# Expert rows read back by token chunk inside the expert loop, and the last shared gate product placed ahead of it

**Profiler page.** How to read it: one execution, slowest core, us unless ns; L and a number is a source line. 1 busy time by engine, 2 the same in 40 slices (tenths; PEclk the granted TensorE clock), 3 DMA queues, 4 the chain that set the end, 5 groups by cost and what they waited for, 6 DMA issues and landing times. The chain is left out here.

```text
span 760.2 us, 10520 instructions
## 1 busy us (share of the span) xinstructions
PE 642.7 (85%) x3166; PEld 406.6 (53%) x3166; DVE 592.7 (78%) x1040; ACT 438.4 (58%) x790; POOL 475.6 (63%) x393
## 2 busy tenths in 40 slices
PE   7779778996599875578886999999999989799991
PEld 5333213351134310145444899989998964588860
DVE  6787889899998999998887777677797866444328
ACT  3576797697997888757673454545454331344420
POOL 4079689888998999999762333323444446156540
PEclk9899887998689985588999999999999999899997
DMA  7093244426144445844025843534342132445318
GB/s 190 22 215 71 61 97 111 111 63 152 26 102 100 112 111 127 231 110 105 11 83 146 254 141 116 184 120 144 120 142 93 47 112 84 129 152 161 113 39 296
DMA packets 61621, 91.35 MB, mean 120 GB/s; under 512 B 13589, under 2 KB 46552, under 8 KB 61566
## 3 DMA queue, kind: packets, MB, share of 16 engines
q1 hardware_dynamic: 52190, 76.19, 38.0%
q0 software_dynamic: 3936, 8.72, 3.1%
q10 hardware_dynamic: 5440, 5.77, 2.3%
HBM read 36.54 MB, written 22.62 MB: 78 GB/s over the span
## 5 line engine op out<-in xcount | busy, mean ns | idle before, releaser
L610 DVE TENSOR_TENSOR_SCAN h<-ps,hlast,b_in 128x512 f32<-128x512 f32 x256 | 306.3, 1261 | 9.5 <-ACT ps L501 8.3
L305 POOL TENSOR_TENSOR b_in<-rep,b_rep 128x1024 f32<-128x1024 f32 x126 | 294.4, 2359 | 28.9 <-DVE h L610 28.7
L501 ACT ACTIVATE ps<-rep,neg_a 128x512 f32<-128x512 f32 x256 | 171.3, 684 | 43.2 <-DVE h L610 42.4
L818 PE MATMUL ps<-h,pick 128*32 128x512 f32 x512 | 80.2, 705 | 39.7 <-DVE h L610 39.5
L651 PE MATMUL ps<-xnT,w_in 128*128 128x512 f32 x128 | 64.6, 653 | 9.9 <-ACT xnT L358 4.7
L1122 POOL DMA_INDIRECT rows_by_token<-yt,yrow x46 | 44.7, 972 | 43.7 <-issue 28.2
L1261 DVE TENSOR_TENSOR p_lo<-ps,p_hi 128x512 fp32r<-128x512 f32 x64 | 35.1, 592 | 36.1 <-ACT p_hi L1133 35.0
L1529 PE MATMUL ps<-v_hi,p_hi 128*128 128x256 f32 x208 | 59.9, 288 | 1.2 <-DVE x_res L1384 1.2
L818 PEld LDWEIGHTS ps<-h,pick 128*32 128x32 f32 x512 | 10.9, 115 | 91.5 <-DVE h L610 77.8
L1529 PE MATMUL ps<-v_lo,p_hi 128*128 128x256 f32 x208 | 58.4, 281 | 0.0
L1529 PE MATMUL ps<-v_hi,p_lo 128*128 128x256 f32 x208 | 58.2, 280 | 0.0
(11 more groups left out here) (269 smaller groups left out, 1372.1 us busy)
## 6 DMA issues: line engine op xcount, KB each, us to landing
rep<-dt_u SPq DMA_DIRECT2D x248, 128.0 KB, 2.4
mask_sb<-in_mask_BxSxS_ik_dram SPq DMA_DIRECT2D x16, 800.5 KB, 4.6
xt<-rows_by_block SPq DMA_DIRECT2D x23, 258.0 KB
rows_by_block<-pad SPq DMA_DIRECT2D x4, 1032.0 KB, 9.3
rows_by_token<-pad ACTq DMA_DIRECT2D x4, 1024.0 KB, 6.1
yb<-rows_by_token SPq DMA_DIRECT2D x4, 512.0 KB, 6.3
w_exp<-L_ffn_expert_gate_w_dram SPq DMA_DIRECT2D x15, 128.0 KB
w_exp<-n_L_ffn_expert_up_w_dram SPq DMA_DIRECT2D x15, 128.0 KB
```

The source lines that it names most:

```text
L305: pool.tensor_tensor(b_in[:, (t - 1) % NB:(t - 1) % NB + 2, :], u_rep[:, n % 2, j - 1:j + 1, :], b_rep[q % 2][:, g, :].unsqueeze(1).to_bro ...
L501: act.activation(psA[:, t % NDA, :], dt_rep[:, n % 2, j, :], ACT.Exp, scale=neg_a[:, k:k + 1]).then_inc(exp_ready, 1)
L610: dve.tensor_tensor_scan(h[:, QC * (s % NH) + j, :], psA[:, t % NDA, :], b_in[:, t % NB, :], hlast[:, k:k + 1], ALU.mult, ALU.add).then_in ...
L818: last = pe.matmul(psY[32 * j:32 * j + 32, :], pick[:, :], h[:, QC * (s % NH) + j, :], start=False, stop=(g == NG - 1))
```

**Timings so far.**

- time, median of 3 runs: 759.01 us (758.87 to 760.02)
- span of the profiled execution: 760.2 us
- TensorE (PE) busy: 642.7 us, 85%
- VectorE (DVE) busy: 592.7 us, 78%
- GpSimd (POOL) busy: 475.6 us, 63%
- ScalarE (ACT) busy: 438.4 us, 58%
- 720 to 730 us: TensorE busy, data moved: 9.93 us, 14 GB/s
- 740 to 750 us: TensorE busy, data moved: 3.94 us, 338 GB/s

**Task.**

```python
probs = softmax(flat @ router_w + router_bias)
top_w, top_i = top_k(probs, 2)
norm_w = top_w / (sum(top_w) + 1e-06)
combine = sum(one_hot(top_i, 16) * norm_w[..., None], axis=1)
routed = combine[:, 15:16] * flat                     # expert 15 is the identity
for e in range(15):
    y = silu(flat @ expert_gate_w[e]) * (flat @ expert_up_w[e]) @ expert_down_w[e]
    routed = routed + combine[:, e:e + 1] * y
gate = conv1d_causal(hidden, conv_w, taps=3)
shared = silu(gate) * (hidden @ shared_up_w) @ shared_down_w
x = x + shared + routed                               # x: 2048 x 256, float32
```

**Change tried.** The read of `rows_by_token` is split by token chunk. The reads of the first two chunks are issued inside the loop, behind the load of pair 17 and of pair 21, once those pairs' rows that can belong to the chunk have landed (11 and 15 pairs); VectorE adds their rows in steps 17 to 24, one tile a step. The third chunk's read is issued behind the last loads, once 19 pairs have landed, and only the last chunk's read waits for all 23. The stores are cut anew, the first two sent between the reads. The read buffer holds 12 tiles instead of 16, the last chunk using the slots of the first. The gate product of the last shared chunk and its Silu move ahead of the loop, and its up product comes first behind it. The order of the shared adds against the row sums changes with it.

```diff
@@ -88,9 +88,10 @@
 NTILE = 46
 NPAIR = NTILE // 2
 XT, YT = 4, 3
-PIECES = ((0, 1), (1, 1), (2, 2), (4, 2), (6, 2), (8, 2), (10, 3), (13, 3))
-SUMS = ((0, 1), (1, 1), (2, 2), (4, 2), (6, 2), (8, 2), (10, 3), (13, 2), (15, 1))
-STORES = ((0, 2), (2, 2), (4, 2), (6, 2), (8, 2), (10, 3), (13, 2), (15, 1))
+LAST_PAIR = [min((2 * (c + 1) * BANK + NX * (P - 1)) // P, NTILE) // 2 for c in range(NCH)]
+READ_AFTER = {LAST_PAIR[0] + 6: 0, LAST_PAIR[1] + 6: 1}
+SUM_AT = {LAST_PAIR[c] + 6 + r: CHT * c + r for c in range(2) for r in range(CHT)}
+STORES = ((0, 4), (4, 4), (8, 4), (12, 2), (14, 1), (15, 1))
 AWAY = 1.0e6
 MASK_GAP = 430
 W_GAP = 6376
@@ -919,7 +920,7 @@
             sgt, ht, yt = sb("sgt", [P, 2, 2, FI], F32, second), sb("ht", [P, 2, 2, FI], F32, second), sb("yt", [P, YT, 2, DM], F32, second)
             xt = sb("xt", [P, XT, 2, ROW], F32, second)
             with ExitStack() as end:
-                yb = sb("yb", [P, NT, 2 * DM], F32, end)
+                yb = sb("yb", [P, NT - CHT, 2 * DM], F32, end)
             sb("gap2", [P, W_GAP], F32, second)
             w_all = sb("w_exp", [P, NX, WE], F32, second)
 
@@ -955,7 +956,7 @@
         hT_ps, hT_ready = sem("hT_ps"), sem("hT_ready")
         y_ps, yt_ready, yrow_ready = sem("y_ps"), sem("yt_ready"), sem("yrow_ready")
         y_out = [sem(f"y_out{i}") for i in range(YT)]
-        yb_in = [sem(f"yb_in{i}") for i in range(len(PIECES) - XT)]
+        yb_in, same_added, first_added = [sem(f"yb_in{c}") for c in range(NCH - 1)], sem("same_added"), sem("first_added")
         o_ready, stored = sem("o_ready"), sem("stored")
 
         cv_src = [bank[k][:, 0:KS * P].rearrange("p (t n) -> p t n", t=KS) for k in range(KE)]
@@ -969,18 +970,25 @@
 
         yv = y_dram.rearrange("(t p k) d -> p t (k d)", p=P, k=2)
 
-        def load_y(eng, n):
-            t, k = PIECES[n]
-            eng.dma_start(yb[:, t:t + k, :], yv[:, t:t + k, :]).then_inc(piece_in(n)[0], 16)
-
-        def piece_in(n):
-            if n < len(yb_in):
-                return yb_in[n], 16
-            i = n - len(yb_in)
-            return xt_in[i], 16 * (len(range(i, NPAIR, XT)) + 1)
+        def pairs_out(eng, c):
+            for i in range(YT):
+                eng.wait_ge(y_out[i], 32 * len(range(i, LAST_PAIR[c], YT)))
+
+        def load_y(eng, c):
+            pairs_out(eng, c)
+            for t in range(CHT * c, CHT * (c + 1), 2):
+                eng.dma_start(yb[:, t:t + 2, :], yv[:, t:t + 2, :]).then_inc(yb_in[c], 16)
+
+        def load_last(eng, r):
+            t = CHT * (NCH - 1) + r
+            eng.dma_start(yb[:, r, :], yv[:, t, :]).then_inc(xt_in[r], 16)
 
         def wait_y(eng, t):
-            eng.wait_ge(*piece_in([n for n, (a, k) in enumerate(PIECES) if a <= t < a + k][0]))
+            c, r = divmod(t, CHT)
+            if c < NCH - 1:
+                eng.wait_ge(yb_in[c], 32)
+            else:
+                eng.wait_ge(xt_in[r], 16 * (len(range(r, NPAIR, XT)) + 1))
 
         def store(eng, n):
             t, k = STORES[n]
@@ -1038,12 +1046,16 @@
                     sp_.wait_ge(xT_ps, s - XT + 1)
                     sp_.wait_ge(yrow_ready, s - XT + 1)
                 sp_.dma_start(xt[:, s % XT, :, :], xs_dram[2 * s * P:2 * (s + 1) * P, :].rearrange("(a p) c -> p a c", p=P)).then_inc(xt_in[s % XT], 16)
-
-            for i in range(YT):
-                sp_.wait_ge(y_out[i], 32 * len(range(i, NPAIR, YT)))
-            for n in range(len(PIECES)):
-                load_y(sp_, n)
-            for n in range(0, len(STORES), 2):
+                if s in READ_AFTER:
+                    load_y(sp_, READ_AFTER[s])
+
+            store(sp_, 0)
+            load_y(sp_, 2)
+            store(sp_, 1)
+            pairs_out(sp_, NCH - 1)
+            for r in range(CHT):
+                load_last(sp_, r)
+            for n in (2, 3, 5):
                 store(sp_, n)
             sp_.wait_ge(stored, 16 * len(STORES))
 
@@ -1232,14 +1244,10 @@
                     if i >= YT:
                         act.wait_ge(y_out[i % YT], 32 * (i // YT))
                     act.activation(yt[:, i % YT, :, :], psY[i % 2].rearrange("p (a n) -> p a n", a=2), ACT.Copy).then_inc(yt_ready, 1)
+            silu(3)
             for s in range(NPAIR + 2):
                 tile_step(s)
-            silu(3)
-
-            for i in range(YT):
-                act.wait_ge(y_out[i], 32 * len(range(i, NPAIR, YT)))
-            for n in range(1, len(STORES), 2):
-                store(act, n)
+            store(act, 4)
 
         @block.vector
         def _(dve):
@@ -1471,10 +1479,18 @@
             route_weights(NCH - 1)
 
             def same(t):
-                last = dve.scalar_tensor_tensor(x_res[:, t, :], xn3[:, t, 0:DM], w_same[:, t:t + 1], x_res[:, t, :],
-                                                ALU.mult, ALU.add)
-                if t == NT - 1:
-                    link(last)
+                dve.scalar_tensor_tensor(x_res[:, t, :], xn3[:, t, 0:DM], w_same[:, t:t + 1], x_res[:, t, :],
+                                         ALU.mult, ALU.add).then_inc(same_added, 1)
+
+            def add_row(t, k):
+                slot = t % (NT - CHT)
+                if k == 0:
+                    wait_y(dve, t)
+                    dve.wait_ge(same_added, t + 1)
+                else:
+                    dve.wait_ge(first_added, t + 1)
+                dve.scalar_tensor_tensor(x_res[:, t, :], yb[:, slot, k * DM:(k + 1) * DM], pp[:, k, t:t + 1], x_res[:, t, :],
+                                         ALU.mult, ALU.add).then_inc(o_ready if k else first_added, 1)
 
             def tile_step(s):
                 if s < NPAIR:
@@ -1484,6 +1500,8 @@
                         last = dve.scalar_tensor_tensor(yrow[:, j:j + 1], xt[:, s % XT, a, DM + 1:DM + 2], e_at[:, j:j + 1], xt[:, s % XT, a, DM:DM + 1],
                                                         ALU.not_equal, ALU.add)
                     last.then_inc(yrow_ready, 1)
+                if s in SUM_AT:
+                    add_row(SUM_AT[s], 0)
                 if 0 <= s - 2 < NPAIR:
                     i = s - 2
                     dve.wait_ge(hT_ps, i + 1)
@@ -1497,29 +1515,21 @@
                         dve.wait_ge(hT_ps, i - 1)
                     dve.tensor_tensor(ht[:, i % 2, :, :], sgt[:, i % 2, :, :], psG[i % 2].rearrange("p (a n) -> p a n", a=2)[:, :, FI:2 * FI],
                                       ALU.mult).then_inc(ht_ready, 1)
+                if s in SUM_AT:
+                    add_row(SUM_AT[s], 1)
                 if s < NT:
                     same(s)
+            dve.wait_ge(shared_added, 2)
             for s in range(NPAIR + 2):
                 tile_step(s)
 
-            shared_add(2)
             gated(3)
-            for t0, n in SUMS:
-                if t0 == 8:
-                    dve.wait_ge(shared_added, NCH - 1)
-                if t0 == 10:
-                    shared_add(3)
-                    dve.wait_ge(shared_added, NCH)
-                for t in range(t0, t0 + n):
-                    wait_y(dve, t)
+            for c in range(2, NCH):
+                shared_add(c)
+                dve.wait_ge(shared_added, c + 1)
                 for k in range(2):
-                    for t in range(t0, t0 + n):
-                        last = dve.scalar_tensor_tensor(x_res[:, t, :], yb[:, t, k * DM:(k + 1) * DM], pp[:, k, t:t + 1], x_res[:, t, :],
-                                                        ALU.mult, ALU.add)
-                        if k == 1:
-                            last.then_inc(o_ready, 1)
-                    if k == 0:
-                        link(last)
+                    for t in range(CHT * c, CHT * (c + 1)):
+                        add_row(t, k)
 
         @block.tensor
         def _(pe):
@@ -1691,6 +1701,7 @@
             gate(2)
             down(1)
             up(2)
+            gate(3)
 
             pe.wait_ge(tab_ready, 1)
             pe.wait_ge(w_exp_in, 16 * 3 * NX)
@@ -1706,6 +1717,8 @@
                 if s < NPAIR:
                     held[s] = [expert(2 * s + a) for a in range(2)]
                     pe.wait_ge(xt_in[s % XT], 16 * (s // XT + 1))
+                    if s == 1:
+                        pe.wait_ge(sg_ready, NCH)
                     if s >= 2:
                         pe.wait_ge(xT_ready, s - 1)
                     for k in range(KE):
@@ -1750,10 +1763,9 @@
             for s in range(NPAIR + 2):
                 tile_step(s)
 
+            up(3)
             pe.wait_ge(yt_ready, NPAIR)
             down(2)
-            gate(3)
-            up(3)
             down(3)
 
 
```

**Outcome.** The kernel now needs 1.2% less time.

The changed kernel takes 749.4 us (748.55 to 749.79) against 758.94 us, a ratio of 0.9882 with a 95% interval of 0.9867 to 0.9897: 9.5 us faster by the medians and 9.0 by the ratio, where 13.2 were forecast. Its profiled execution has a span of 748.1 us and an own time of 749.79 us; in each run whose span and time are both known the time is 1.7 to 1.9 us over the span. TensorE is busy for 641.3 us (86%), VectorE for 591.7 us (79%): the work is the same, its place is not.

A forecast was written before the change was run, and what follows sets the result against it. TensorE was taken to bound the expert loop, VectorE's row sums the stretch behind it. About 1.5 us gained at entry, nothing lost in the loop and a shorter tail gave 746.7 profiled, 13.5 less; predicted 745.8 us, between 742.8 and 750.0.

The forecast's parts named there:

- The tail: Behind the loop: read issued near 736, last eight VectorE adds end at 744.5, store 2.2 us, end 746.7 against 760.2.
- the entry: Ahead of the loop: moved gate product fills TensorE's idle time, full clock; first expert products end near 656.5, about 1.5 us gained.
- The adds belong inside the loop: Expert loop: eight steps each take two more adds of about 0.44 us on VectorE, which has room; nothing lost.
- The loop: Expert loop, where TensorE sets the pace: the extra VectorE adds and 3 MB of reads cost nothing.
- The transfers in the loop: Expert loop: 3 MB of reads run beside loads that are issued several steps ahead; nothing lost.
- The sum: Whole kernel: profile ends at 746.7, 13.5 us less; predicted time 745.8 us, between 742.8 and 750.0.
- The forecast's losing case: Loop's last eight steps: reads or VectorE waits delay TensorE 2 us each, 16 lost against 13.5, near 761.5; slower 0.03.

**Why the direction was right and the gain too large.**

The main cause of the gain is the read. Before, VectorE could start its row sums only some 10 us behind the last down product (at 738.34 against 728.15 in a second trace of that kernel), and then needed 15.5 us for them in one piece. Now three of the four megabytes are read while TensorE still works, VectorE has half of the rows added when the loop ends and those of the third chunk at hand, and the stretch from the last down product to the end fell from 27.8 to 15.6 us. With the readback alone, the gate product put back behind the loop, the kernel took 751.67 us against 757.84; with the gate product moved alone it took 758.11, no change. Both together took 749.4 against 758.94. So the gate product's move is worth something only once the read is out of the way, by these medians some 2 to 3 us; the intervals of the two ratios (0.9872 to 0.993 and 0.9867 to 0.9897) overlap, so that share is not clear of the noise.

- *The tail, forecast 12 us shorter (13.5 in all, 1.5 of them from the entry).* Right. The forecast left 15.8 us behind the last down product (from about 730.9 to 746.7), and 15.6 were measured: VectorE's last add ended 13.0 us behind that product, where 13.6 were forecast, and the last store took 2.6 us instead of 2.2. (Eight adds of 0.44 us from 740.8 end at 744.3 and not at the forecast's 744.5.) The order of the ends was as forecast: VectorE's adds, not the last megabyte, for which it waited 0.17 us.
- *The adds belong inside the loop.* The forecast took that for part of the gain; as placed, it is not. With the reads in the loop and all 32 adds behind it the kernel took 749.57 us, against 749.02 for the changed kernel in the same comparison. What counts is that the rows have arrived; the 16 adds in the loop save 2.3 us behind it and cost 2 us in it. Placed so that they hold up less, they save 2.6 us behind it for 0.5 us in it, by the trace of the kernel that took 747.09 us.
- *The loop, forecast to lose nothing.* Wrong, by 2 us: from the end of the first expert products to that of the last down product it took 76.3 and 76.5 us in two traces, against 74.3 before. VectorE had the time, as argued, but not at that point: the first add of each of the eight steps stands ahead of the hT copy, the copy of the transposed gated rows on which TensorE's down products wait. With the add moved behind the copy the loop took 74.8 us and the kernel 747.09 us; with the reads alone in the loop it took 74.3. From the end of the hT copy to the next step's weight load 1.7 us pass in a step without the add (707.55 less 705.84 in the run with the adds behind the loop), and that load stands only 0.2 us ahead of its matmuls (707.76), so about half of a delay of 0.4 us of the copy reaches TensorE: three of the lengthened steps grew by 0.15 to 0.23 us. Between the two TensorE's program has the down products and two register loads of expert numbers; that TensorE works these off in order, and so reaches the transposes late, was argued from the program and not measured by itself.
- *The transfers in the loop, forecast to cost nothing.* Right for the reads taken alone, as the run with the reads but no adds in the loop shows. With the late copy two steps grew by 0.69 and 0.57 us, more than the copy's delay of 0.4, and the same two in both traces of the changed kernel; they begin within 3 us of the issue of the second chunk's read and of the first store. With the add behind the copy the first of them is back to its old length and the second is still 0.4 us longer. What the transfers have to do with these two steps was not separated and stays open.
- *The entry, forecast to gain 1.5 us.* The mechanism was right, the size belonged to one execution. The gate product fills TensorE's idle time ahead of the loop, and the first expert products run in 1.86 instead of 2.81 us, at the upper of the clock's two levels (granted clock 1.00 against 0.63). But from the end of the third up product to that of the first expert products it now takes 8.4 us in every trace, and before it took 10.0 us in the profiled execution, 7.3 in a second one, and 8.1 in the run with the gate product put back. In the profiled execution VectorE had stood still for 2.87 us ahead of the loop, unlike in any other trace here, and the rows came that much later. Against the 7.3 and the 8.1, 1.1 and 0.3 us are lost there.
- *The sum.* The forecast span of 746.7 us was close to the measured 748.1 and 746.8. But it was taken off the span of 760.2 us, and about the same difference then off the median of 759.0 us (13.5 off that gives 745.5; the forecast says 745.8 and names no reason for the 0.3). A second trace of the kernel before had a span of 756.0 at a time of 757.77; by the same difference of 1.8 us the median belongs to a span of about 757.2, so 3 of the 13.5 us were the profiled execution's own. From the second traces, 756.0 less 746.8, the gain is 9.2 us: 12.2 behind the loop, less 2.2 in it, less 1.1 at the entry, and 0.3 from the stages ahead. The median differences, 9.5 and 9.6 us, agree.
- *The forecast's losing case* (TensorE held up by 2 us in each of the loop's last eight steps, 16 us in all) had the right mechanism, and an eighth of the size: 2 us in all.

**What to carry to other kernels.**

When a long read stands behind the last write, split it by what is already final, and move that part under the loop; here it mattered far less whether the arithmetic on it moved too, and removing another wait first only uncovered the read. An engine with spare time is not free at every point: put extra work behind the operation that another engine waits for next, not ahead of it. Before a saving is worked out from idle time in one trace, set its span against the run times and look upstream of that idle time for a wait without a named cause.

**What the runs showed that was not expected.**

- VectorE waited once for 2.87 us ahead of an instruction whose input had been made by TensorE 3.5 us earlier (its products ended at 630.75 and were read at 634.29); the trace names no cause, and the seven other traces of this kernel and its variants lack that wait. What it was stays open.
- TensorE's clock fell to its lower level after an idle time of 1.94 us and another of 0.80 us (granted clock 0.50 from 650 to 651 us): the first expert products then took 2.79 us in the second trace of the kernel before, and 1.86 us where the gate product filled the gap. After two such idle times (2.10 and 0.79 us) in the run with the gate product put back, they took 3.43 us, at a granted clock of 0.50 throughout.
- Behind the changed kernel's loop VectorE is idle for 2.63 and 1.04 us ahead of the third chunk's adds, which take 3.26 us. That most of them would fit there follows from these numbers; no run moved them.
